# Routed experts on chosen batches only, in ten tiles of two batches, with float32 adaptive products

### Which function is being tuned?

```python
topk_w, topk_i = jax.lax.top_k(gate_scores, 2)          # 8 batches, 4 experts
w_be = jnp.sum(topk_w[..., None] * onehot, axis=1)      # zero for two experts of each batch
for e in range(4):
    h = gelu(x @ ew1[e] + eb1[e])                       # (8, 128, 128) @ (128, 512)
    y = h @ ew2[e] + eb2[e]
    out = out + w_be[:, e][:, None, None] * mask[e][None, :, None] * y
x = x + out + gelu(x @ sw1 + sb1) @ sw2 + sb2
...
w = gelu(layernorm(cond) @ W1 + bias1) @ W2 + bias2     # the adaptive product
a1, b1, a2, b2 = split(w)                               # each (8, 128, 8)
mid = gelu(x @ base_down + (x @ a2) @ b2.T)
x = x + x + mid @ base_up.T + (mid @ b1) @ a1.T         # (the first x is the layer's own residual)
```

### What was edited?

The shared expert comes first, for both halves (8 chunks). The routed experts then run in ten tiles of two batches: one tile for each expert and six spare tiles, whose expert is found at run time. VectorE computes from the weights which batch stands in each of 20 slots and which expert each spare tile has; engines load these numbers into registers. GpSimd gathers the two batches of each tile by register addresses, a DMA copies the weights of a spare tile's expert, and a chunk holds two hidden parts of 256 columns. VectorE adds each tile's batches to the sum at register addresses; in a spare tile it does so by regions of tokens, with a weight each. The adaptive products are float32 with W2 unsplit and stand between the shared expert and the tiles; the middle and output products all stand after the last tile. The second half of x is rounded by ScalarE rather than by a DMA.

```diff
-    ORDER = (SHARED, 0, 3, 1, 2)
-    CHUNKS = HALVES * NE * NC
+    ORDER = (SHARED,) + tuple(range(E))
+    DENSE = HALVES * NC
+    OWN = E
+    SPARE = (TOP * B + E) // PAIR - OWN
+    TILES = OWN + SPARE
+    SLOTS = PAIR * TILES
+    PN = PAIR * T
+    PER = NC // 2
+    CHUNKS = DENSE + TILES * PER
+    UNITS = HALVES + TILES
...
+    def h_parts(i):
+        if i < DENSE:
+            return [(i % NC, slice(0, HB * T))]
+        c = (i - DENSE) % PER * 2
+        return [(c, slice(0, PN)), (c + 1, slice(PN, 2 * PN))]
...
+        DVE_ROUNDS = (11, 15, 19, 23, CHUNKS - 1)
...
+        def tile_weights(u):
+            if u < HALVES + OWN:
+                e = SHARED if u < HALVES else u - HALVES
+                return w_hi[:, e], w_lo[:, e]
+            n = (u - HALVES - OWN) % NW
+            return spare_hi[:, n], spare_lo[:, n]
+        PIECES = tuple((b, b + 2) for b in range(0, B, 2))
...
+            def copy_spare(n):
+                e = expert[PAIR * n]
+                if n >= NW:
+                    sp.wait_ge(y_ok, last(HALVES + OWN + n - NW) + 1)
+                for to, src in ((spare_hi, w_hi), (spare_lo, w_lo)):
+                    sp.dma_start(to[:, n % NW].bitcast(F32).rearrange("p f h -> p (f h)"),
+                                 src[:].bitcast(F32).rearrange("p e f h -> p (e f h)")[:, bass.ds(e * 2 * H, 2 * H)]
+                                 ).then_inc(spare_in[n], 16)
+            for n in range(NW):
+                copy_spare(n)
...
+            pool.wait_ge(x_in[1], 16)
+            pool.wait_ge(x_hi_ok, 2)
+            pool.tensor_tensor(x_lo[:, half(1), :], xT[:, half(1), :], x_hi[:, half(1), :].bitcast(F32),
+                               ALU.subtract).then_inc(x1_lo, 1)
             load_hi(3)
             load_hi(4)
+            pool.memset(wspread[:].bitcast(F32), 0.0).then_inc(wspread_zero, 1)
+            places()
+            weight_lo(2)
             weight_lo(3)
-            weight_lo(4)
-            weight_lo(5)
             pool.wait_ge(shifted_ok, 1)
             pool.tensor_tensor(grown[:], base_e, shifted[:], ALU.pow).then_inc(exp_ok, 1)
-            pool.dma_start(x_hi[:, half(1), :], xT_d[:, half(1), :]).then_inc(x1_hi_in, 16)
-            for c in range(2):
-                rs = slice(c * R // 2, (c + 1) * R // 2)
-                pool.dma_start(W2_hi[:, rs, :], W2_d[:, rs, :]).then_inc(W2_hi_in[c], 16)
-            for k in range(6, 2 * NE):
+            for k in range(4, 2 * NE):
...
+            def gather(t):
+                if t >= NX:
+                    u = HALVES + t - NX
+                    pool.wait_ge(z_ok, z_count(last(u), 1))
+                for j in range(PAIR):
+                    pool.tensor_copy(xg[:, :, PAIR * (t % NX) + j, :],
+                                     xs[:].rearrange("p k b t -> p k (b t)")[:, :, bass.ds(batch[PAIR * t + j], T)]
+                                     ).then_inc(xg_ok, 1)
+            def add_bias(hf):
+                b = half(hf)
+                for g, (_, p0, n) in enumerate(REGIONS):
+                    pool.tensor_tensor(acc[:, b, p0:p0 + n], acc[:, b, p0:p0 + n],
+                                       br[:, g, b].unsqueeze(2).broadcast_to([128, HB, n]),
+                                       ALU.add).then_inc(xb_ok, 1)
+            gather(0)
+            gather(1)
...
+                if kind == 0:
+                    gather(5)
+            for t in range(6, TILES):
+                gather(t)
...
+            def chunk(i, of):
+                for n, (c, _) in enumerate(h_parts(i)):
+                    gelu(i, n, of(c))
+                if i not in DVE_ROUNDS:
+                    hidden_hi(i)
+            for i in range(DENSE):
+                chunk(i, lambda c: cols[:, EB1 + SHARED * NC + c:EB1 + SHARED * NC + c + 1])
+                if i == 0:
+                    x_rounded(1)
+                if i in (2, 4):
+                    weight_hi(4 if i == 2 else 5)
+            for i in range(DENSE, first(HALVES + OWN)):
+                e = unit(i) - HALVES
+                chunk(i, lambda c: cols[:, EB1 + e * NC + c:EB1 + e * NC + c + 1])
+            act.wait_ge(numbers_ok, 1)
+            _, expert = nc.values_load_multi_w_load_instructions(
+                numbers[1:2, PAIR * OWN:SLOTS], engines=(act.engine,), min_val=0, max_val=E - 1,
+                skip_runtime_bounds_check_because=NUMBERS_SOUND)
+            for i in range(first(HALVES + OWN), CHUNKS):
+                e = expert[PAIR * (unit(i) - HALVES - OWN)]
+                chunk(i, lambda c: cols[:, EB1:EB1 + NE * NC][:, bass.ds(e * NC + c, 1)])
...
+            def z_first(i, n):
+                u = unit(i)
+                c, place = h_parts(i)[n]
+                hi, _ = tile_weights(u)
+                xh, xl = x_parts(i)
+                o = Z[i % NZ][:, place].rearrange("p (b t) -> p b t", t=T)
+                ws = slice(c * 128, (c + 1) * 128)
+                opening = n == 0 and i == first(u)
+                if opening:
+                    if u < HALVES:
+                        pe.wait_ge(x_hi_ok, u + 1)
+                    else:
+                        pe.wait_ge(xg_ok, PAIR * (u - HALVES + 1))
+                    wait_first(i, 0)
+                if n == 0 and i >= NZ:
                     pe.wait_ge(lo_ok, i - NZ + 1)
-                pe.matmul(o, w_hi[:, e, f, ws], x_hi[:, xs, ts], start=True, stop=False)
-                if c == 0:
-                    pe.wait_ge((x_lo_ok, x1_lo)[hf], 1)
-                pe.matmul(o, w_hi[:, e, f, ws], x_lo[:, xs, ts], start=False, stop=False)
-            def z_last(i):
-                _, e, c, _ = unit(i)
-                o, (e, f, ws), (xs, ts) = z_tiles(i)
-                if c == 0:
-                    wait_split(pe, 2 * ORDER.index(e))
-                pe.matmul(o, w_lo[:, e, f, ws], x_hi[:, xs, ts], start=False, stop=True).then_inc(z_ok, 1)
+                pe.matmul(o, hi[:, 0, ws], xh, start=True, stop=False)
...
+            def adaptive(r):
 
                 pe.wait_ge(wide_ok, 2)
                 pe.wait_ge(logits_read, 1)
-                for r in range(r0, r1):
-                    pe.wait_ge(W2_lo_ok, r + 1)
-                    ws = wide[:, r * 128:(r + 1) * 128]
-                    pe.matmul(S[0][:], ws, W2_hi[:, r, :], start=(r == 0), stop=False)
-                    mm = pe.matmul(S[0][:], ws, W2_lo[:, r, :], start=False, stop=(r == R - 1))
-                if r1 == R:
+                pe.wait_ge(W2_in[r // (R // 2)], 16)
+                mm = pe.matmul(S[0][:], wide[:, r * 128:(r + 1) * 128], W2[:, r, :], start=(r == 0), stop=(r == R - 1))
...
+                pe.wait_ge(acc_ok, acc_count(UNITS - 1))
+                pe.wait_ge(merged, 1 + b0 // HB)
...
+            for i in range(2, DENSE):
+                z_product(i)
+                if i == 6:
+                    logits()
+                if i >= LAG:
+                    y_product(i - LAG)
+            adaptive(0)
+            adaptive(1)
+            y_product(DENSE - 3)
+            adaptive(2)
+            adaptive(3)
+            y_product(DENSE - 2)
+            adaptive(4)
+            spread_weights()
+            adaptive(5)
+            y_product(DENSE - 1)
+            adaptive(6)
+            adaptive(7)
+            side = {10: [spread_slots], 20: [lambda: merge(0)], 22: [lambda: merge(1)],
+                    CHUNKS + LAG - 1: [lambda: merge(2)]}
+            for i in range(DENSE, CHUNKS + LAG):
                 if i < CHUNKS:
-                    z_first(i)
-                    z_last(i)
+                    z_product(i)
                 for job in side.get(i, []):
                     job()
-                if i >= LAG:
+                if i >= DENSE + LAG:
                     y_product(i - LAG)
-            out_product(0)
-            for n in range(1, len(PIECES)):
+            merge(3)
+            for n in range(len(PIECES)):
                 mid_product(n)
-            for n in range(1, len(PIECES)):
+            for n in range(len(PIECES)):
                 out_product(n)
...
+            def count_batches():
+                dve.wait_ge(wbc_copied, 1)
+                nc.vector.tensor_scalar(eb(taken[:]), by_expert(128), 0.0, None, ALU.is_gt).then_inc(route_step, 1)
+                dve.wait_ge(route_step, 1)
+                dve.wait_ge(places_ok, 8)
+                nc.vector.tensor_tensor_scan(count[:], keep[:].rearrange("p e b -> p (e b)"), taken[:], 0.0,
+                                             ALU.mult, ALU.add).then_inc(count_ok, 1)
+            def spare_places():
+                dve.wait_ge(count_ok, 1)
+                nc.vector.tensor_scalar(over[:], eb(count[:])[:, :, B - 1], PAIR - 0.5, 0.5, ALU.subtract,
+                                        ALU.max).then_inc(route_step, 1)
+                nc.vector.tensor_tensor(eb(raised[:]), eb(count[:]),
+                                        own_place[:].unsqueeze(2).broadcast_to([128, E, B]),
```

(212 more changed lines are left out.)

324 lines of the change are left out of this document (156 added, 168 removed).

### Where does the old version spend its time?

The page is one execution under the profiler, slowest core; times in us unless marked ns, Lnnn a source line. Parts: engine busy times, 40 slices in busy tenths (PEclk is TensorE's granted clock), DMA queues, the critical chain, the costliest instruction groups (busy, mean ns, idle before and its releaser), DMA issues.

```text
span 68.9 us, 1132 instructions
## 1 busy us (share of the span) xinstructions
PE 64.5 (94%) x318; PEld 53.3 (77%) x318; DVE 52.9 (77%) x144; ACT 51.3 (74%) x91; POOL 38.3 (56%) x48
## 2 busy tenths in 40 slices
PE   3987999999999999999999999999999999999940
PEld 3745757588877889997888878888788899999830
DVE  0359988977999998837399966597999969878740
ACT  0837699999999888965777777899998669685400
POOL 6591679998799908999999900000599500000000
PEclk9999999999999999999999999999999999999999
DMA  0989999999999993000000000330030000000053
GB/s 2 228 229 340 328 407 432 420 409 433 378 391 339 418 371 114 10 10 0 0 0 0 0 0 0 86 76 0 0 76 0 0 0 0 0 5 0 0 190 114
DMA packets 4070, 10.00 MB, mean 145 GB/s; under 512 B 536, under 2 KB 1312, under 8 KB 3552
## 3 DMA queue, kind: packets, MB, share of 16 engines
q1 hardware_dynamic: 3040, 6.36, 27.0%
q0 software_dynamic: 720, 3.41, 14.1%
q10 hardware_dynamic: 304, 0.16, 0.8%
HBM read 9.02 MB, written 0.52 MB: 138 GB/s over the span
## 4 chain that ended last, share of the span: by engine, by line
PE 87%; DMA 5%; DVE 2%; ACT 1%; SPq 1%; issue 1%; DVEq 0%
PE Y L530 12%; PE Y L525 12%; PE Z L501 12%; PE Z L498 12%; PE Z L508 12%; PE Y L528 12%; DMA xT<-in_xT 5%; PE S L557 3%; PE S L556 3%; PE Z L599 1%; PE S L577 1%; PE S L576 1%; PE S L599 1%; PE S L590 1%; DVE x_lo L646 1%; PE Z L590 1%
## 5 line engine op out<-in xcount | busy, mean ns | idle before, releaser
L435 ACT ACTIVATE Z<-Z,cols 128x512 f32<-128x512 f32 (+1 forms) x40 | 24.2, 604 | 7.7 <-PE Z L508 7.1
L833 DVE TENSOR_TENSOR h_lo<-Z,h_hi 128x512 fp32r<-128x512 f32 (+1 forms) x40 | 24.4, 615 | 5.9 <-ACT h_hi L445 5.8
L445 ACT ACTIVATE h_hi<-Z 128x512 fp32r<-128x512 f32 (+1 forms) x39 | 21.2, 545 | 1.2
L498 PE MATMUL Z<-x_hi,w_hi 128*128 128x512 f32 (+1 forms) x40 | 14.6, 366 | 0.5 <-DVE w_hi L636 0.5
L525 PE MATMUL Y<-h_hi,w_hi 128*128 128x512 f32 (+1 forms) x40 | 14.9, 373 | 0.0
L530 PE MATMUL Y<-h_lo,w_hi 128*128 128x512 f32 (+1 forms) x40 | 14.8, 371 | 0.0
L501 PE MATMUL Z<-x_lo,w_hi 128*128 128x512 f32 (+1 forms) x40 | 14.7, 368 | 0.0
L528 PE MATMUL Y<-h_hi,w_lo 128*128 128x512 f32 (+1 forms) x40 | 14.6, 364 | 0.0
L508 PE MATMUL Z<-x_hi,w_lo 128*128 128x512 f32 (+1 forms) x40 | 14.5, 366 | 0.0
L353 POOL TENSOR_TENSOR w_lo<-w,w_hi 128x512 fp32r<-128x512 f32 x9 | 11.4, 1296 | 3.0 <-DVE w_hi L636 2.4
L389 POOL TENSOR_TENSOR W_lo<-W,W_hi 128x512 fp32r<-128x512 f32 x8 | 10.1, 1304 | 2.0 <-DMA W_hi<-in_W 2.0
(11 more groups left out here) (121 smaller groups left out, 71.3 us busy)
## 6 DMA issues: line engine op xcount, KB each, us to landing
w<-in_w SPq DMA_DIRECT2D x10, 256.0 KB, 5.7
W<-in_W SPq DMA_DIRECT2D x2, 1024.0 KB, 9.9
W_hi<-in_W POOLq DMA_DIRECT2D x2, 1024.0 KB, 9.6
w_hi<-in_w POOLq DMA_DIRECT2D x2, 512.0 KB, 9.3
xT<-in_xT SPq DMA_DIRECT2D x2, 256.0 KB, 3.9
x_hi<-in_xT POOLq DMA_DIRECT2D x1, 256.0 KB, 6.1
other<-summand SPq DMA_DIRECT2D x4, 64.0 KB, 2.3
out<-oT SPq DMA_DIRECT2D x1, 256.0 KB, 2.1
```

The lines of the kernel that those rows point to most:

```text
L435: nc.scalar.activation(Z[i % NZ][:, 0:n], Z[i % NZ][:, 0:n], ACT.Gelu_apprx_tanh, bias=cols[:, b:b + 1]).then_inc(h_ok, 1)
L445: nc.scalar.activation(h_hi[:, i % NH, 0:n], Z[i % NZ][:, 0:n], ACT.Copy).then_inc(hi_ok, 1)
L498: pe.matmul(o, w_hi[:, e, f, ws], x_hi[:, xs, ts], start=True, stop=False)
L833: nc.vector.tensor_tensor(h_lo[:, s, 0:n], Z[i % NZ][:, 0:n], h_hi[:, s, 0:n].bitcast(F32), ALU.subtract).then_inc(lo_ok, 1)
```

### How fast was the old version?

| | before |
|---|---|
| time, median of 3 runs | 70.65 us (70.37 to 70.71) |
| the profiled execution, its own time | 70.72 us |
| span of its profile | 68.9 us |
| TensorE busy | 64.5 us (94%), 318 instructions |
| VectorE busy | 52.9 us (77%), 144 instructions |
| ScalarE busy | 51.3 us (74%), 91 instructions |
| GpSimd busy | 38.3 us (56%), 48 instructions |
| share of TensorE in the chain that ended last | 87% |

### What did the forecast say?

TensorE was taken to set the time, working almost without a gap before the change. The terms -8.7 + 3.3 + 3.0 + 1.5 + 2.4 gave +1.5 us; with small parts hidden, 71.8 us, range 67.5 to 76.5.

### Did it help?

The kernel takes 86.72 us (median of 5 runs, 85.6 to 88.72) against 70.65 us before (5 runs, 70.37 to 70.8): 1.22 times as long, 95% interval 1.2144 to 1.2255. Plain times are medians of all runs.

A forecast was written before the change was run, and what follows sets the result against it.

The forecast's parts named there:

- Chosen batches: Expert part on TensorE: 8 x 6 products of 512 columns plus 20 x 12 of 256 near 0.12 us; 8.7 us less.
- Float32 adaptive products: Eight adaptive products of 512 columns at about 0.9 us take 7.0 us instead of 3.7 for sixteen; 3.3 us more.
- Routing: Ahead of the tiles: VectorE steps, loads, first gather some 6 us; GpSimd's exponent 3 us later; 3 us of idle TensorE.
- Split of the second half of x: Before the shared expert: ScalarE and GpSimd now split this half, holding the shared expert some 1.5 us.
- Tail: At the end: no middle or output products run before the last tile, whereas half did; 2.4 us more.
- The fast case of 67.5 us: Strongest way to the other side: adaptive products cover routing wholly and the split hides too; 67.5 us; faster 0.35.

### Why was the prediction wrong?

**The main cause was not in the sum at all.** 71.8 us was forecast and 86.72 us measured, 16.1 us above before. The forecast's sum had product columns, float32 products, routing, the split of x and the tail; it had no term for how the weights of the spare tiles reach TensorE. Those six tiles need 1 MB each, copied into one of three buffers. A buffer is free only after the last Y product of the tile that used it, which TensorE does three chunks after that tile's last Z product; the copies for the last three tiles thus were issued 1.3, 1.3 and 2.4 us before TensorE wanted them (the last behind products at the lower clock), and took 4.35, 5.16 and 4.28 us until the product began. TensorE waited 3.06, 3.86 and 1.85 us, each wait holding back the product that frees the next buffer. With a buffer for each spare tile, in room that was free by then, and nothing else altered, the kernel took 74.76 us: 12.0 of the 16.1 us are shown to be these waits, with the low clock that came behind them. With only one buffer more, one wait of 1.28 us was left of 8.8 us.

The Trainium skill's page "DMA: Bandwidth & Descriptors", section "Anatomy of one DMA — SWDGE (gpsimd) path", has a fit of 2.0 us and the bytes over 436 GB/s; by it an estimate for 1 MB is 4.4 us. These copies, from one place in SBUF to another and issued by SyncE, go by another kind of queue, yet the trace agrees for two of them (4.35 and 4.28 us); the one between took 5.16 us.

**The clock was left out.** The forecast priced products by the spacing of a TensorE that never paused. After the gap ahead of the tiles the granted clock was 0.50 (the lower level, 1.2 GHz) from 30 to 38 us in the profiled run, and 256 columns took 0.21 us, not 0.12 us. It fell again around the waits for copies. Yet keeping TensorE busy through that gap, with 14 products whose result nobody reads, won only 1.1 us by medians, with three buffers (85.64 us, a difference within the spread of the runs) as with six (73.67 against 74.76 us). One reason is that VectorE could take no tile's hidden part before 34 us anyway. What the low clock costs also differs from run to run: with six buffers and the gap idle, the runs at a mean clock of 0.976 or 0.977 took 74.36 to 74.8 us and the one at 0.932 took 76.57 us. The Trainium skill's page "TensorE: Matmul & The Clock Gate", section "HAM oscillation — how this bites in real kernels", describes a kernel whose waits for DMA between groups of products put each next group on the lower clock; the trace agrees in part: behind the wait of 3.06 us the products ran at half speed at once, behind that of 3.86 us only from 67.0 us on, 1.6 us into the work, and behind that of 1.85 us at full speed.

**Point by point, the other terms.**
- Chosen batches, 8.7 us less: the size was right. 256 columns started every 0.12 us at the upper clock, as estimated.
- Float32 adaptive products, 3.3 us more: right; one took 0.86 us against the 0.9 us said. The Trainium skill's page "FP8 and Floating Point Precision", section "TensorE Precision Notes", has float32 as four passes; the trace has 0.86 us, against 0.23 us for an fp32r product of as many columns: 3.7 times.
- Routing, 3 us of idle TensorE: this term was too small. The wait ahead of the first tile was 3.5 us (3.8 us with six buffers), and with six buffers and no low clock about 1.7 us more went in pauses between the first tile and the first spare one (an estimate: 78 products at 0.12 us and two small ones in 11.4 us), so some 5.5 us in all. The mechanism was only half right. GpSimd did not reach the exponent 3 us later: its nine new constants took under 1 us (12.06 to 12.94 us) and the exponent began at 15.85 us, as before. Instead the spread of the weights stood behind adaptive products (VectorE idle 2.06 us for it), from the spread weights to the first gather it was 8.7 us and not 6 us (20.90 to 29.58 us), and after the numbers VectorE's own list ran until 34 us. When the numbers were fixed ones, known from the start, the first tile began at 26.0 us, not at 30 us, and the kernel with six buffers took 76.13 us, against 74.76 us with computed numbers: no gain, since TensorE then waited 2.05 and 1.30 us for results on that list. The time without the list was not measured.
- Split of the second half of x, 1.5 us: TensorE waited 0.5 us for it.
- Tail, 2.4 us more: 2.8 us measured with six buffers and the busy gap (8.4 us from the last expert product to the end, 5.6 us before).

**The other side.** The fast case of 67.5 us needed the adaptive products to cover the routing wholly; they end at 26.9 us, and VectorE starts the tiles' first hidden part at 34. With the waits for copies and the low clock both removed, by six buffers and the busy gap, the kernel still took 73.67 us, 1.039 times before. So the terms that were in the sum were 1.9 us too small in all, most of it routing, and the 12 us that were not in it put the time far above the forecast.

### What carries over to other kernels?

A buffer that is refilled by a copy needs a lead: put the moment at which its last reader ends (with the lag of a software pipeline counted in) against the moment at which the next user wants it, and compare with the copy's time; here three buffers and 1.3 us of lead for a copy of 4.3 to 5.4 us cost 12 us, and one buffer more took all but 0.2 to 1.0 us of it back at a like mean clock. When the engine that waits is also the one that frees the next buffer, the waits don't overlap but form a chain. Room for more buffers may lie in tensors that are dead by then, here the unsplit weights.

### What was not expected of the hardware?

- The lower level of the clock outlasts its cause: in the profiled run of the changed kernel, after 3.5 us without work, the granted clock stayed at 0.50 from 30 to 38 us, with TensorE at work in 7.6 of these 8 us (columns: stretch, its length, busy time and count of TensorE, its weight loads, VectorE, ScalarE and GpSimd, then the granted clock, the DMA share and GB/s):

```profile
30.00:32.00 2.00, 1.62 (x7) 1.62 (x8) 1.56 (x4) 0.00 (x0) 1.88 (x6) 0.50 0.71 283
32.00:34.00 2.00, 2.00 (x12) 2.00 (x11) 0.00 (x0) 1.90 (x5) 2.00 (x6) 0.50 1.01 399
34.00:36.00 2.00, 2.00 (x9) 1.66 (x9) 1.83 (x4) 1.94 (x5) 2.00 (x6) 0.50 1.02 404
36.00:38.00 2.00, 2.00 (x11) 2.00 (x11) 1.94 (x5) 0.98 (x3) 2.00 (x5) 0.50 1.03 414
38.00:40.00 2.00, 2.00 (x13) 2.00 (x12) 1.50 (x3) 0.63 (x2) 2.00 (x4) 0.62 0.46 143
40.00:44.00 4.00, 4.00 (x36) 4.00 (x35) 2.16 (x5) 3.78 (x9) 3.55 (x9) 1.00 0.00 0
```

- Loading 20 numbers into registers seems to hold an engine for about 2 us: the numbers were done at 27.76 us and GpSimd's first gather began at 29.58 us, 1.8 us later; on VectorE it was 2.5 us, between 31.2 and 33.8 us in the kernel with six buffers and the busy gap, where the profile shows nothing that it waited for. In the program the loads are what stands between; no run left them out.
